# A 4-bit feed-forward: LayerNorm roots taken per batch, a rounding sum moved to the step's end, down products two steps later

## What was changed

The statistics of each batch are aggregated on DVE inside the attention loop, and POOL takes the root of that batch and the negative product of mean and root right there, one batch behind its residual sum; the fold and the root over all tiles are gone, and so is the DVE instruction that made the product. ACT waits for the roots of the pair that it normalises; the constants of the feed-forward (`f_base`, and the new `f_floor`) are set by POOL behind the last root. In the feed-forward loop the subtraction of h (`h_sum`) goes from DVE to POOL, that of the activation (`a_sum`) is done a step later and behind the scaling, the scale is made with `scalar_tensor_tensor` instead of `tensor_scalar`, the down products come two steps later (s-5, was s-3), with their transposes ahead of the gate and up products and their matmuls last on PE, and the orders on ACT and POOL change to fit. The loop has one step more.

```diff
@@ -1689,6 +1689,7 @@
                 dve.wait_ge(m["added"], b + 1)
                 for k in range(TPB):
                     dve_ln_tile_stats(dve, ln[3], TPB * b + k)
+                dve_ln3_fold(dve, b)
 
             dve.wait_ge(m["consts"], 6)
             dve.tensor_reduce(kmask, head_of.rearrange("p (h r) -> p h r", r=4), AX_X, ALU.max).then_inc(m["kmask"], 1)
@@ -1713,12 +1714,33 @@
                 xs = x[:, b * TPB:(b + 1) * TPB, :]
                 pool.tensor_tensor(xs, xs, b_y[b % 2].rearrange("p (t e) -> p t e", t=TPB), op=ALU.add)\
                     .then_inc(m["added"], 1)
-
-        ffn = sems("ffn", "loaded w_step wq wT_mm wT diag wd_mm wdT ready xhat xT_mm hT h_mm max inv h_norm h_sq h_magic "
+                if b:
+                    pool_ln3(pool, b - 1)
+            pool_ln3(pool, NB - 1)
+
+        ffn = sems("ffn", "loaded w_step wq wT_mm wT diag wd_mm wdT fold root base xhat xT_mm hT h_mm max inv h_norm h_sq h_magic "
                    "h_sum h_rounded hq a_norm a_sq a_magic a_sum a_rounded aq")
         for name, shared_with in (("gu_mm", "gu_mm"), ("silu", "silu"), ("act", "act"), ("qT_mm", "tA_mm"), ("qT", "slot_T"),
                                   ("aT_mm", "tB_mm"), ("aT", "ex_T"), ("down", "y_mm"), ("added", "y")):
             ffn.update({name: moe[shared_with], name + "0": LIVE})
+        LN3_ROOT = 4
+
+        def dve_ln3_fold(dve, b):
+            for t in range(TPB * b, TPB * b + TPB):
+                dve.wait_ge(ln[3]["stat"], ln[3]["stat0"] + t + 1)
+                dve.bn_aggr(lnt[:, 1:7:5, t], stats[:, t, :]).then_inc(ffn["fold"], 1)
+
+        def pool_ln3(pool, b):
+            f, ts, n = ffn, slice(TPB * b, TPB * b + TPB), LN3_ROOT * b
+            pool.wait_ge(f["fold"], TPB * b + TPB)
+            pool.tensor_scalar(lnt[:, 6, ts], lnt[:, 6, ts], EPS, None, ALU.add).then_inc(f["root"], 1)
+            pool.wait_ge(f["root"], n + 1)
+            pool.tensor_tensor(lnt[:, 7, ts], lnt[:, 6, ts], half[:, ts], op=ALU.pow).then_inc(f["root"], 1)
+            pool.wait_ge(f["root"], n + 2)
+            for t in range(TPB * b, TPB * b + TPB):
+                pool.tensor_scalar(lnt[:, 0, t:t + 1], lnt[:, 1, t:t + 1], lnt[:, 7, t:t + 1], -1.0,
+                                   ALU.mult, ALU.mult).then_inc(f["root"], 1)
+
         s_out = sem("out_stored")
 
         NPAIR = NT // 2
@@ -1727,8 +1749,7 @@
         wdT = weights[:, 2048:2048 + NB * 3 * P].rearrange("p (b f e) -> p b f e", b=NB, f=3)
         r = Region()
         wd_diag = [weights[:, 5120 + i * P:5120 + (i + 1) * P] for i in range(2)]
-        nmr = r.take(NT)
-        f_base = r.take(1)
+        f_base, f_floor = r.take(1), r.take(1)
         f_x, f_hT, h_sq, hq, xT = ([r.take(PP) for _ in range(2)] for _ in range(5))
         h_magic = [r.take(PP, BF16) for _ in range(2)]
         f_magic = [r.take(PW, BF16) for _ in range(2)]
@@ -1913,27 +1934,30 @@
             pe.wait_ge(f["wdT"], 2 * NB)
             x_T(0)
             h_back(0)
-            for s in range(NPAIR + 4):
+            for s in range(NPAIR + 5):
                 if s + 1 < NPAIR:
                     x_T(s + 1)
                 if 0 <= s - 1 < NPAIR:
                     q_T(s - 1)
+                if 0 <= s - 5 < NPAIR:
+                    a_T(s - 5)
+                if 0 <= s - 1 < NPAIR:
                     gate_up(s - 1)
                 if s + 1 < NPAIR:
                     h_back(s + 1)
-                if 0 <= s - 3 < NPAIR:
-                    a_T(s - 3)
-                    down(s - 3)
+                if 0 <= s - 5 < NPAIR:
+                    down(s - 5)
 
         def act_ffn(act):
             f = ffn
 
             def normal(t):
+                act.wait_ge(f["root"], LN3_ROOT * (t + 1))
                 for n in range(2):
                     if t >= 2 and n == 0:
                         act.wait_ge(f["xT_mm"], t - 1)
                     act.activation(f_x[t % 2][:, n * P:(n + 1) * P], x[:, 2 * t + n, :], ACT.Identity,
-                                   bias=nmr[:, 2 * t + n:2 * t + n + 1], scale=lnt[:, 7, 2 * t + n:2 * t + n + 1])\
+                                   bias=lnt[:, 0, 2 * t + n:2 * t + n + 1], scale=lnt[:, 7, 2 * t + n:2 * t + n + 1])\
                        .then_inc(f["xhat"], 1)
 
             def modulate(t):
@@ -1980,25 +2004,25 @@
                 rest_ = W1 - 2 * P
                 act.activation(aT[t % 2][0:rest_, :, 2, :], FB[0:rest_, :, 2 * P:3 * P], ACT.Copy).then_inc(f["aT"], 1)
 
-            act.wait_ge(f["ready"], 2)
+            act.wait_ge(f["base"], 1)
             normal(0)
             normal(1)
             modulate(0)
-            for s in range(NPAIR + 4):
+            for s in range(NPAIR + 5):
                 if s + 1 < NPAIR:
                     modulate(s + 1)
+                if 0 <= s - 1 < NPAIR:
+                    q_T(s - 1)
+                if 0 <= s - 5 < NPAIR:
+                    a_T(s - 5)
+                if s < NPAIR:
+                    h_magic_(s)
                 if s + 2 < NPAIR:
                     normal(s + 2)
                 if 0 <= s - 1 < NPAIR:
-                    q_T(s - 1)
-                if s < NPAIR:
-                    h_magic_(s)
+                    silu(s - 1)
                 if 0 <= s - 2 < NPAIR:
                     a_magic(s - 2)
-                if 0 <= s - 1 < NPAIR:
-                    silu(s - 1)
-                if 0 <= s - 3 < NPAIR:
-                    a_T(s - 3)
 
         AB, HB = slice(0, PW // QB), slice(PW // QB, NBK)
 
@@ -2010,9 +2034,14 @@
                 xt = x[:, 2 * t:2 * t + 2, :]
                 dve.tensor_tensor(xt, F_Y, xt, ALU.add).then_inc(f["added"], 1)
 
-            dve.wait_ge(ln[3]["root"], ln[3]["root0"] + 1)
-            dve.scalar_tensor_tensor(nmr, lnt[:, 1, :], -1.0, lnt[:, 7, :], ALU.mult, ALU.mult).then_inc(f["ready"], 1)
-            for s in range(NPAIR + 4):
+            def a_sum(t):
+                dve.wait_ge(f["a_magic"], t + 1)
+                if t >= 2:
+                    dve.wait_ge(f["aq"], t - 1)
+                dve.tensor_tensor(f_sum[t % 2], f_magic[t % 2], f_norm[t % 2], ALU.subtract).then_inc(f["a_sum"], 1)
+
+            dve.wait_ge(f["base"], 2)
+            for s in range(NPAIR + 5):
                 h, a, q = s, s - 2, s % 4
                 with_h, with_a = h < NPAIR, 0 <= a < NPAIR
                 n = (1 if with_h else 0) + (1 if with_a else 0)
@@ -2037,38 +2066,32 @@
                                           apply_absolute_value=True).then_inc(f["max"], 1)
                     done = min(s + 1, NPAIR) + max(0, min(s - 1, NPAIR))
                     dve.wait_ge(f["max"], done)
-                    dve.tensor_scalar(f_scale[q][:, cols], f_max[q][:, cols], 1.0 / 6.0, 1e-12, ALU.mult, ALU.max)\
+                    least = f_floor.to_broadcast([P, cols.stop - cols.start])
+                    dve.scalar_tensor_tensor(f_scale[q][:, cols], f_max[q][:, cols], 1.0 / 6.0, least, ALU.mult, ALU.max)\
                        .then_inc(f["inv"], 1)
                     dve.wait_ge(f["inv"], 2 * s + 1)
                     dve.reciprocal(f_inv[q][:, cols], f_scale[q][:, cols]).then_inc(f["inv"], 1)
                     dve.wait_ge(f["inv"], 2 * s + 2)
                     if with_h:
+                        if h >= 3:
+                            dve.wait_ge(f["hq"], h - 2)
                         dve.scalar_tensor_tensor(blocks_of(h_norm[h % 3]), blocks_of(F_H), SHRINK, widen(f_inv[q][:, HB]),
                                                  ALU.mult, ALU.mult).then_inc(f["h_norm"], 1)
                     if with_a:
-                        if a >= 2:
-                            dve.wait_ge(f["a_sum"], a - 1)
                         dve.scalar_tensor_tensor(blocks_of(f_norm[a % 2]), blocks_of(f_act[a % 2]), SHRINK,
                                                  widen(f_inv[q][:, AB]), ALU.mult, ALU.mult).then_inc(f["a_norm"], 1)
-                if 0 <= s - 4 < NPAIR:
-                    add(s - 4)
-                if with_h:
-                    dve.wait_ge(f["h_magic"], h + 1)
-                    if h >= 3:
-                        dve.wait_ge(f["hq"], h - 2)
-                    dve.tensor_tensor(h_sum[h % 3], h_magic[h % 2], h_norm[h % 3], ALU.subtract)\
-                       .then_inc(f["h_sum"], 1)
-                if with_a:
-                    dve.wait_ge(f["a_magic"], a + 1)
-                    if a >= 2:
-                        dve.wait_ge(f["aq"], a - 1)
-                    dve.tensor_tensor(f_sum[a % 2], f_magic[a % 2], f_norm[a % 2], ALU.subtract)\
-                       .then_inc(f["a_sum"], 1)
+                if 0 <= s - 3 < NPAIR:
+                    a_sum(s - 3)
+                if 0 <= s - 5 < NPAIR:
+                    add(s - 5)
 
         def pool_ffn(pool):
             f = ffn
 
             def h_out(t):
+                pool.wait_ge(f["h_magic"], t + 1)
+                pool.wait_ge(f["h_norm"], t + 1)
```

(12 more changed lines are left out.)

## The program it belongs to

```python
def _layernorm(x, axis=-1, eps=1e-05):
    m = jnp.mean(x, axis=axis, keepdims=True)
    v = jnp.var(x, axis=axis, keepdims=True)
    return (x - m) / jnp.sqrt(v + eps)

def fp4_quant_dequant(x):                       # BLOCK = 16
    xb = x.reshape(shape[:-1] + (shape[-1] // BLOCK, BLOCK))
    scale = jnp.maximum(jnp.max(jnp.abs(xb), axis=-1, keepdims=True) / 6.0, 1e-12)
    xn = xb / scale
    idx = jnp.searchsorted(_MID, jnp.abs(xn))   # nearest of 0, .5, 1, 1.5, 2, 3, 4, 6
    return (_GRID[idx] * jnp.sign(xn) * scale).reshape(shape)

x = x + ga * _L1_attn_ref(h, ...)
h = _layernorm(x, axis=-1) * (1 + cb) + sb
gate = fp4_linear(h, w_gate)                    # 128 -> 352
y = fp4_linear(h, w_up)                         # 128 -> 352
x = x + gb * fp4_linear(silu(gate) * y, w_down) # 352 -> 128
```

## Where the time went without the edit

| what | value |
|---|---|
| time, median of 3 runs | 476.81 us (473.78 to 477.28) |
| profiled execution: its time, its span | 473.8 us, 471.9 us |
| busy over the span | PE 78%, DVE 63%, ACT 47%, POOL 35% |
| feed-forward, first ACT instruction to last DVE sum | 386.1 to 469.4 us of the span |
| root of 128x2 on POOL elsewhere in the kernel (L524) | 0.767 us mean |
| root of 128x16 (L300) | 2.926 us mean |
| gate and up products of a pair (L1888), transposes of a pair's activation (L1899), in the full steps | 2.63 us, 0.82 us |
| h transposes (L1870), DVE product L2031, DVE sum L2011 | 0.38, 0.87, 0.42 us |
| DVE subtraction L2059 of h, L2065 of the activation | 0.42 us, 1.04 us |
| POOL L2073, L2078, L2083, L2088 | 0.68, 0.62, 1.53, 1.39 us |

### One profiled run, no edit

The page is one execution under the profiler, slowest core; times in us unless marked ns, Lnnn a source line. Parts: engine busy times, 40 slices in busy tenths (PEclk is TensorE's granted clock), DMA queues, the critical chain, the costliest instruction groups (busy, mean ns, idle before and its releaser), DMA issues.

```text
span 471.9 us, 10886 instructions
## 1 busy us (share of the span) xinstructions
PE 369.9 (78%) x4184; PEld 232.5 (49%) x4184; DVE 295.1 (63%) x672; ACT 223.8 (47%) x455; POOL 163.0 (35%) x226
## 2 busy tenths in 40 slices
PE   2878899999999997889889974265987625767656
PEld 2454555555555554655556554033665513445535
DVE  6545567777777525378745565555677634787870
ACT  5411566666666663442233334125555426567540
POOL 4630000153255356027347783200010132464622
PEclk9977799999999999899999998559799966899985
DMA  6323121110212096001223203000000000000000
GB/s 162 55 35 48 22 33 53 52 53 3 76 54 75 26 302 173 0 13 50 73 72 89 66 3 89 0 1 1 4 5 4 5 0 0 0 11 20 15 23 23
DMA packets 21689, 21.14 MB, mean 45 GB/s; under 512 B 2983, under 2 KB 16043, under 8 KB 21640
## 3 DMA queue, kind: packets, MB, share of 16 engines
q1 hardware_dynamic: 20136, 18.35, 15.3%
q0 software_dynamic: 1504, 2.12, 1.3%
HBM read 12.80 MB, written 6.27 MB: 40 GB/s over the span
## 4 chain that ended last, share of the span: by engine, by line
PE 56%; DVE 18%; ACT 9%; issue 7%; DMA 4%; POOL 3%; SPq 1%; DVEq 1%; ACTq 0%; POOLq 0%
PE ps L763 9%; PE ps L748 8%; PE ps L852 7%; PE ps L1358 4%; PE ps L1221 2%; DMA arena<-arena 2%; PE ps L1373 2%; DVE arena L1273 2%; DVE arena L2040 2%; PE ps L1546 2%; PE ps L1232 2%; DVE arena L2036 2%; PE ps L1537 1%; DVE arena L2031 1%; ACT arena L1972 1%
## 5 line engine op out<-in xcount | busy, mean ns | idle before, releaser
L950 DVE TENSOR_REDUCE arena<-ps 128x2 f32<-128x512 f32 x128 | 82.7, 687 | 40.0 <-PE ps L748 39.3
L1023 ACT ACTIVATE arena<-ps 128x512 f32<-128x512 f32 x128 | 69.6, 595 | 39.2 <-PE ps L763 39.1
L748 PE MATMUL ps<-arena 32*128 32x256 f32 x512 | 82.4, 426 | 3.2 <-DVE arena L950 1.8
L763 PE MATMUL ps<-arena 32*128 32x256 f32 x512 | 72.3, 411 | 1.2 <-ACT arena L740 0.9
L748 PEld LDWEIGHTS ps<-arena 32*128 32x128 f32 x512 | 52.5, 196 | 9.2 <-DVE arena L950 3.0
L763 PEld LDWEIGHTS ps<-arena 32*128 32x128 f32 x512 | 44.9, 190 | 22.1 <-issue 19.3
L852 PE MATMUL ps<-arena 128*9 128x256 f32 (+1 forms) x512 | 39.9, 385 | 0.7 <-ACT arena L1032 0.7
L1186 POOL DMA_INDIRECT routed<-arena x31 | 32.9, 1062 | 21.5 <-DVE arena L1415 12.2
L1221 PE MATMUL ps<-hT,weights 128*128 128x512 f32 x64 | 31.6, 626 | 0.0
L1714 POOL TENSOR_TENSOR x<-x,arena 128x256 f32<-128x256 f32 x8 | 5.8, 731 | 73.1 <-DVE arena L1684 73.1
L1888 PE MATMUL ps<-wmod,arena 128*128 128x352 f32 x64 | 24.0, 524 | 4.4 <-ACT arena L1958 3.6
(11 more groups left out here) (282 smaller groups left out, 785.4 us busy)
## 6 DMA issues: line engine op xcount, KB each, us to landing
arena<-arena SPq DMA_DIRECT2D x34, 64.0 KB
slots<-zeros SPq DMA_DIRECT2D x8, 258.0 KB, 8.9
arena<-slots SPq DMA_DIRECT2D x16, 129.0 KB, 2.2
bc<-mod_rows SPq DMA_DIRECT2D x8, 256.0 KB, 3.0
weights<-in_wgu SPq DMA_DIRECT2D x8, 256.0 KB, 3.7
x<-in_x SPq DMA_DIRECT2D x4, 256.0 KB, 5.1
weights<-in_wdn SPq DMA_DIRECT2D x2, 512.0 KB, 7.6
arena<-routed SPq DMA_DIRECT2D x4, 256.0 KB, 3.7
```

The source lines that it names most:

```text
L748: return pe.matmul(NAT_BANK[(4 * group + j) % 3][:, qt * SEQ:(qt + 1) * SEQ], qp[32 * r_:32 * r_ + 32, b // 2, g, at + qt * P:at + (qt + 1 ...
L763: return pe.matmul(t_bank(4 * group + r_)[:, kt * SEQ:(kt + 1) * SEQ], kp[32 * r_:32 * r_ + 32, b // 2, g, at + kt * P:at + (kt + 1) * P], ...
L950: dve.tensor_reduce(by_head[:, :, NAT_ROWS[j], g2], NAT_BANK[fill % 3].rearrange("p (t k) -> p t k", t=TPB), AX_X, ALU.max).then_inc(s["na ...
L1023: act.activation(prob[fill % 10], t_bank(fill), ACT.Exp, scale=SCALE).then_inc(s["exp"], 1)
```

## Forecast, written ahead of the run

The prediction took one chain through the in-order engines, not one engine, to set the time where the change acts. Sum: 476.8 - 1.5 (start) - 8 (full steps) + 1 (end) = 468 us, range 462 to 474.

## Measured

The edit cost 0.65% of the run time.

The kernel with the change takes 480.47 us (median of 20 runs, 475.53 to 484.74) against 476.78 us before (20 runs, 473.71 to 484.05). The ratio is 1.0065, 95% interval 1.0039 to 1.0092: slower by 0.65%, where a gain of 1.8% was forecast. The profiled execution after has a span of 475.4 us (before: 471.9).

A forecast was written before the change was run, and what follows sets the result against it.

The forecast's parts named there:

- The full steps: Six feed-forward loop steps between DVE products: a chain through DVE gets shorter, 38 us instead of 46, 8 us gained.
- the three without down products: First three of the six full feed-forward steps: some 5.7 us a step, set by DVE and ACT.
- the three with them: Full feed-forward steps with down products: a new loop over DVE and PE, with ACT out of phase, about 6.9 us each.
- The end: Feed-forward end: three pairs instead of two behind the last scaling, 4 us each at full clock; mean loss 1 us.
- the two steps ahead: Two steps ahead of the feed-forward's last pairs: claimed to gain about 2 us.
- the third pair: Extra pair behind the last scaling in the feed-forward's end: claimed to cost 0 to 6 us more.
- The start: Between attention and feed-forward: roots per batch replace the 2.92 us root, so ACT begins about 1.5 us earlier.
- the last batch's root: POOL, before the feed-forward: still needs about 1.4 us, and work for earlier batches delays the last residual sum by some 0.7.
- The scale: DVE's 60-column scale in each full feed-forward step: loses most of its wait beside POOL, 0.8 us.
- The rival: Full steps stay near 7.8 us and three end pairs drain at half clock: about 481 us; chance of slower 0.06.

## Afterwards

### Why the prediction was wrong

The prediction gave 468 us: 1.5 us gained at the start of the feed-forward, 8 in its six full steps, 1 lost in its end. Measured was a ratio of 1.0065, about 3 us lost. The main cause is TensorE's clock: in the changed kernel it ran at 1.2 GHz for a part of two full steps and for most of the last three pairs. With 16 extra matmuls in TensorE's waits, whose results nobody uses, the clock stayed at 2.4 GHz from the first full step to the end, and the changed kernel took 469.42 us, ratio 0.9857 (0.983 to 0.9885), within about 2 us of the forecast. Of the 10 us that they took off, 8.3 lie in the feed-forward by the two profiles (3.2 in the full steps, 5.1 behind them) and 2.0 ahead of it, where nothing had been added.

**The full steps: the clock was left out, and the sum at full clock is partly luck.** The prediction took the six steps before, 45.7 us, as a chain through DVE that the change shortens, and reckoned 38. The step that failed is this term of 8 us: 3.9 were measured, and 7.1 with the clock held. The six took 41.8 us, because the granted clock fell in two of them: a gate and up product took 4.21 us instead of 2.63 after TensorE had stood idle for 2.3 us, and the step came to 8.0 us; the other came to 9.4. With the extra matmuls they took 6.5 and 7.9 at full clock, and with the feed-forward part of the change alone, without an extra matmul, the clock stayed up in the first of the two, which took 6.5 as well. The clock fell in the same step of the kernel before too (0.78, a product of 4.29 us), but there it cost nothing: the step took 7.8 us, and also 7.8 where the clock stayed up in it, in the kernel before with extra matmuls. So this fall did not come with the change; the change made the step short enough for the fall to count.

At full clock the six steps took 38.6 us together, but the three without down products took 5.5, 6.5 and 6.5 where 5.7 each was forecast, and the three with them 7.9, 6.5 and 5.7 where 6.9 was, so the near sum of 38 comes in part from misses that cancel. The 6.5 us fit a chain over TensorE and ACT from one gate and up product to the next (silu, squares, rounding, modulation, transposes, copy: 6.4 us with the product); with the squares taken out from behind silu these steps took 7.1 to 7.4 us and not less, as silu then waited behind them for DVE's scaling, so that this chain sets them is not shown.

**The end: the loss was taken too low.** The prediction put three pairs behind the last scaling instead of two, at 4 us each at full clock or 6 at half, expected 2 us back in the two steps ahead, and took a loss of 1 as the mean. The two steps ahead gave back 0.5 us, and the third pair cost 4.6. The clock fell in the first of the three pairs, and pairs 6 and 7 took 6.0 us each, as they did before. From DVE's product in step 8 (pair 6) to the last sum the changed kernel took 28.2 us, against 24.1 before: a loss of 4.1. With the clock held the same stage took 23.1, a gain of 1.0, although it still has the third pair, and the last pairs took 4.1 us each. Whoever moves work behind the last busy step must price it at the clock that the end has, and the profile before showed it: 0.50 over its last 14.6 us.

**The start: the price was wrong.** The prediction charged the last batch's root, 1.4 us, and 0.7 for a delayed sum, against the 2.92 us of the large root; that leaves 0.8 us, and the rest of its gain of 1.5 has no term. From DVE's last product of the attention to ACT's first instruction of the feed-forward it was 6.17 us before. In the changed kernel it was 5.43 where the clock was at half and the last two batches came 2.1 us apart, and 6.64 where the clock stayed up, in the run with extra matmuls, and they came 1.4 us apart: POOL does 1.6 us of root work for every batch, in order, with a residual sum of 0.73 us each to do as well. So the new start gained 0.7 us or lost 0.5. With the roots per batch alone, nothing else changed, the kernel measured 1.0007 (0.9978 to 1.0035) of the time before; a gain of 1.5 us would be 0.9969.

In the changed kernel's profile ACT nevertheless started 20.4 us behind the last softmax, against 17.9 before. That comes from the end of the attention and not from the roots: its last products ran at half clock from 374 us on, and from the last softmax to DVE's last product it took 15.0 us instead of 11.8. The kernel before with extra matmuls in its feed-forward, its attention and its large root untouched, met the same fall: 14.8 us there, and 21.0 to ACT's start. So the clock falls there in some executions of either kernel; whether the change makes that more frequent, these few profiles do not settle.

**The scale was said to escape POOL; it does not.** The prediction took 0.8 us a step off for making the scale with another instruction. In three of eight steps it still took 1.20, 1.19 and 1.27 us beside a POOL instruction of 1.37 or 1.43, ending when that ended, and 0.22 to 0.25 in the others. In those five POOL stood idle or its instruction was just ending, so the gain there comes from where POOL's work lies in the step and not from the new form. The Trainium skill, "SBUF — State Buffer", section "Who interferes with whom", says that a VectorE instruction with two SBUF inputs contends with a GpSimd instruction that reads SBUF; by that rule the new form, with the maxima and the floor as two inputs from SBUF, is no cure, and the trace agrees (1.20 against 0.22 us).

**The rival was half right.** It held that the end of three pairs runs at half clock, which it did for two of them and a part of the other, and that the steps stay near 7.8 us, which they did not: they took 7.0 on the mean, 5 us less for the six. That its 481 us lies close to the measured 480.5 is in part luck: the late start of the profile, 2.5 us, it did not name.

The Trainium skill, "TensorE: Matmul & The Clock Gate", section "A second HAM failure mode: psum-queue depth-cycling", tells of a kernel in which short idle times between groups of matmuls make the clock go back and forth; the traces agree: 0.79, 1.00 and 0.82 in three steps one after the other, and 1.00 from the first full step on once extra matmuls stood in the idle times.

What the change is worth at a held clock stays open. The kernel before, given 11 extra matmuls of the same kind, came to 0.992 (0.9878 to 0.9962), so the changed kernel with its 16 is some 3 us ahead, with intervals that overlap. But in that run the clock still fell in one full step (0.81), which took 8.8 us instead of 7.8, and two extra matmuls held back the last pair by about 1 us, so at a clock held in both the lead may be smaller.

### What to carry to other kernels

Read the granted clock of each stretch before a change shortens it. A fall of the clock that costs nothing while a chain through another engine sets the step (here 0.78 in a step of 7.8 us) costs time once the step is short enough for the products to set it (8.0 us instead of 6.5). Ask above all which products will run in the end of a loop, and at which of the two levels. Work put off to later steps comes back behind the last busy step, and there it is paid at the clock that the end has. Splitting one operation per stage into one per batch is to be summed up on its engine over the batches that arrive together at the end, not for the last one alone. And two profiles are to be compared stage by stage at the same clock: the late start here looked like the price of the new roots and was a fall of the clock ahead of them.

### What the runs showed of the hardware that was not expected

Extra matmuls, 16 of 128x512 with unused results, made the changed kernel about 2% faster: one took TensorE about 1.0 us at full clock, two of them stood in the time of each of the last pairs, and these still fell from 6.0 to about 4.1 us each. An idle time of TensorE did not by its length alone bring the clock down: in the changed kernel it fell behind one of 2.29 us (ending at 410.56 us) and not behind one of 2.50 in the next step (418.59), then fell within the next one of 2.50 (425.05) and not behind one of 2.55 (446.42). A root of two columns on POOL took 0.72 us where one of 16 took 2.92, and a multiplication of one column 0.26, so the eight small roots with all their parts kept POOL busy for 11.5 us (5.7, 4.0 and 1.8) where one large root took 2.9.
